# Issuing the stacks of the context keys from GpSimd instead of SyncE

## The edit

The function that issues a stack takes the engine as an argument. The step `kc_parts` moves from SyncE's program into GpSimd's, at the same place of the list, behind GpSimd's own piece of the split. GpSimd waits there for the split and, from the fourth item on, for the matmuls that still read the buffer. The other stacks stay on SyncE.

```diff
+        def stack_parts(eng, dst, parts, of_query, split_to, count, done, which=range(PARTS)):
+
+            for part in which:
+                eng.wait_ge(split_to, (count - 1) * SPLIT + PART_AT[part])
+                for other in range(PARTS):
+                    c = part * PARTS + other if of_query else other * PARTS + part
+                    eng.dma_start(dst[c:STACK:BLOCKS], parts[:, part, :]).then_inc(done, 16)
...
-                if kind == "kc_parts":
-
-                    stack_parts(kc_st[n % Q_RING], kc16, False, kc_split, kc_splits(n), kc_stacked[n % Q_RING],
-                                PARTS_OF[k])
...
             pool.wait_ge(e_set, 1)
+            pool.wait_ge(kc_set, Q_RING)
...
                 if turner(n) == "pool":
                     turn_and_split(pool, at, kind, n, k)
+                if kind == "kc_parts":
+                    if n >= Q_RING and k == 0:
+                        pool.wait_ge(pv_done, pv_at(n - Q_RING + 1, 0))
+                    stack_parts(pool, kc_st[n % Q_RING], kc16, False, kc_split, kc_splits(n), kc_stacked[n % Q_RING],
+                                PARTS_OF[k])
```

More of the change, by code:

```diff
@@ L421, in _ @@
             sp.dma_start(row[:], rows.partition_broadcast(P)).then_inc(rows_in, 16)
[L423 to L429, removed]
             sp.wait_ge(kc_set, Q_RING)
@@ L441, in _ @@
                         sp.wait_ge(pv_done, pv_at(n - Q_RING + 1, 0))
-                    stack_parts(q_st[n % Q_RING], q16[n % RING], True, q_split, n + 1, q_stacked[n % Q_RING],
+                    stack_parts(sp, q_st[n % Q_RING], q16[n % RING], True, q_split, n + 1, q_stacked[n % Q_RING],
                                 PARTS_OF[k])
@@ L455, in _ @@
                         sp.wait_ge(pv_done, pv_at(n - RING + 1, 0))
-                    stack_parts(k_st[n % RING], k16, False, k_split, n - SELF * B + 1, k_stacked[n % RING])
+                    stack_parts(sp, k_st[n % RING], k16, False, k_split, n - SELF * B + 1, k_stacked[n % RING])
                 if kind == "turn_max":
```

## What the kernel has to compute

```python
# layer 0, post-norm
q, k, v = heads(x @ Wq.T + bq), heads(ctx @ Wk.T + bk), heads(ctx @ Wv.T + bv)
x = layernorm(softmax(where(mask == 0, -1e9, q @ k.T / sqrt(8))) @ v @ Wo.T + bo + x) * ln_g + ln_b
# layer 1, pre-norm
h = ln(x); q, k, v = rope(h @ sa_wq + sa_bq), rope(h @ sa_wk + sa_bk), h @ sa_wv + sa_bv
x = x + softmax(causal(q @ k.T)) @ v @ sa_wo + sa_bo
h = ln(x); q, k, v = rope(h @ ca_wq + ca_bq), rope(ctx @ ca_wk + ca_bk), ctx @ ca_wv + ca_bv
x = x + softmax(q @ k.T) @ v @ ca_wo + ca_bo
return x + gelu(ln(x) @ fc1_w + fc1_b) @ fc2_w + fc2_b
```

## Baseline

| what | value |
|---|---|
| median of three runs | 448.86 us (447.75 to 450.48) |
| profiled execution, its time and its span | 447.64 us, 445.9 us |
| busy: PE, DVE, ACT, POOL | 364.5, 283.4, 287.6, 202.6 us |
| chain that ended last | PE 40%, ACT 21%, DVE 17%, POOL 7%, issue 6%, DMA 5%, SPq 3% |
| context stacks on SyncE's queue | x72, 19.2 KB each, issue 612 ns at the median |

### Profiler output for the unedited kernel

How to read it: one execution, slowest core, us unless ns; L and a number is a source line. 1 busy time by engine, 2 the same in 40 slices (tenths; PEclk the granted TensorE clock), 3 DMA queues, 4 the chain that set the end, 5 groups by cost and what they waited for, 6 DMA issues and landing times.

```text
span 445.9 us, 7831 instructions
## 1 busy us (share of the span) xinstructions
PE 364.5 (82%) x2864; PEld 189.7 (43%) x2864; DVE 283.4 (64%) x651; ACT 287.6 (65%) x427; POOL 202.6 (45%) x259
## 2 busy tenths in 40 slices
PE   4077988587777879998999979998889789988776
PEld 2044444152333444543445524554435345533554
DVE  3175888999789989972598428875246670730320
ACT  6882654564653446688857746668988888586452
POOL 8212645723869837482755343527531270110220
PEclk9996999898999989999999989999999999996999
DMA  6364522032021202101310121201202121000001
GB/s 196 110 203 122 191 97 73 7 106 91 27 92 50 72 4 71 39 2 47 123 49 2 47 65 44 70 17 46 68 16 90 40 82 42 29 4 1 24 1 48
DMA packets 36738, 27.97 MB, mean 63 GB/s; under 512 B 12495, under 2 KB 35727, under 8 KB 36444
## 3 DMA queue, kind: packets, MB, share of 16 engines
q1 hardware_dynamic: 36700, 27.47, 20.7%
HBM read 5.53 MB, written 1.05 MB: 15 GB/s over the span
## 4 chain that ended last, share of the span: by engine, by line
PE 40%; ACT 21%; DVE 17%; POOL 7%; issue 6%; DMA 5%; SPq 3%; ACTq 0%; DVEq 0%; POOLq 0%
PE ps_o L916 10%; ACT e L615 8%; PE ps_v L855 7%; PE ps_e L881 6%; DVE negm L742 5%; DVE e L715 4%; ACT rot L578 4%; SPq L429 3%; DMA q_flat<-m_tr 3%; PE ps_v L949 3%; PE ps_e L890 2%; PE ps_v L930 2%; PE ps_e L941 2%; PE ps_v L861 2%; ACT hat L627 2%
## 5 line engine op out<-in xcount | busy, mean ns | idle before, releaser
L615 ACT ACTIVATE e<-ps_e 77x1024 f32<-77x1024 f32 (+2 forms) x192 | 147.6, 805 | 67.6 <-PE ps_e L881 25.7
L742 DVE TENSOR_REDUCE negm<-ps_v 128x6 f32<-128x462 f32 (+5 forms) x272 | 154.6, 615 | 50.5 <-PE ps_v L855 27.3
L916 PE MATMUL ps_o<-e,v_st 128*32 128x512 f32 (+3 forms) x768 | 84.5, 513 | 5.8 <-DVE e L715 3.3
L855 PE MATMUL ps_v<-k_flat,q_flat 125*128 125x512 bf16 (+3 forms) x256 | 60.8, 309 | 10.3 <-DVE negm L742 5.9
L538 POOL TENSOR_SCALAR_AFFINE_SELECT e<-e 128x256 f32<-128x256 f32 x96 | 38.9, 413 | 46.8 <-ACT e L615 45.8
L881 PE MATMUL ps_e<-q_flat,k_flat 128*128 128x512 bf16 (+3 forms) x256 | 54.5, 302 | 4.7 <-ACT e L615 1.7
L505 POOL TENSOR_TENSOR rstd<-var,minus_half 128x4 f32<-128x4 f32 x16 | 19.2, 1200 | 69.9 <-DVE var L677 69.5
L531 POOL TENSOR_TENSOR e<-e,weight_t 77x1024 f32<-77x1024 f32 x15 | 37.3, 2494 | 27.5 <-ACT e L615 27.5
L368 POOL TENSOR_TENSOR rot<-rot,tab 128x512 f32<-128x512 f32 (+1 forms) x24 | 26.5, 1124 | 40.0 <-ACT rot L578 40.0
L861 PE MATMUL ps_v<-causal,ident 128*128 128x128 bf16 (+2 forms) x176 | 43.9, 250 | 0.0
L855 PEld LDWEIGHTS ps_v<-k_flat,q_flat 125*128 125x128 bf16 x256 | 22.8, 100 | 43.3 <-DVE negm L742 24.5
(11 more groups left out here) (117 smaller groups left out, 536.1 us busy)
## 6 DMA issues: line engine op xcount, KB each, us to landing
q_flat<-q SPq DMA_DIRECT2D x108, 128.0 KB
k_flat<-k SPq DMA_DIRECT2D x36, 128.0 KB
kc_flat<-kc SPq DMA_DIRECT2D x72, 19.2 KB
w<-in_weights SPq DMA_DIRECT2D x1, 1088.0 KB, 5.2
h_tr<-in_x_t SPq DMA_DIRECT2D x4, 256.0 KB, 3.2
resb<-in_x SPq DMA_DIRECT2D x4, 256.0 KB, 5.1
tab<-in_rope SPq DMA_DIRECT2D x1, 1024.0 KB, 7.8
out<-res SPq DMA_DIRECT2D x4, 256.0 KB, 2.3
```

Source lines behind the costliest of these rows:

```text
L615: act.activation(e[0:keys, place % 2, 2 * u:2 * u + 2, 0:cols], ps_e[0:keys, E_AT[at] % E_RING, :, 0:cols], ACT.Exp).then_inc(e_done, 1)
L742: dve.tensor_reduce(negm[n % RING][:, t, h:h + heads], src[:, 0:heads * keys].rearrange("p (h k) -> p h k", h=heads), AX_X, ALU.max, negat ...
L855: ins = pe.matmul(dst[:, m * keys:(m + 1) * keys], queries[0:M_ROW, h + m, t * P:(t + 1) * P], rhs, start=(m == 0 and a != LAYER0), stop=( ...
L916: ins = pe.matmul(ps_o[32 * j:32 * j + 32, S - cols:S], v_st[n % RING][:, at_v:at_v + 32], e[:, place % 2, j, 0:cols], start=first, stop=l ...
```

## A guess before measuring

Bounds: at the start the tensor engine's wait for the second entry's key stack, in the middle GpSimd's cuts of the self-attention exponentials. Sum 3 + 8 - 3 = 8 us slower: 457 us, range 448 to 469.

## Timing with the edit

The kernel now needs 2.9% more time.

The changed kernel takes 463.85 us at the median of four runs (458.90 to 466.02), the kernel before beside it 449.09 us. The ratio is 1.0288, with an interval of 1.0246 to 1.0331: about 2.9% or 13 us slower. The ratio goes by the undisturbed runs alone, while the profiled execution of the changed kernel (466.02 us, a span of 464.2) is the slowest of the four, at a lower mean clock (0.937 against 0.969 before), and the delays read from its trace add up to 18.3 us and not to 13.

What follows compares the result with a forecast made beforehand.

Steps and rivals of the forecast that it cites:

- That SyncE was seldom the last to release anything: Whole kernel: the 72 issues, 47 us in all at 0.65, leave an engine that is seldom the last to release anything.
- The price of an issue on GpSimd: At all 72 moved issues: 0.65 us as lower bound, twice that as upper, 1.0 us likeliest; nine hold GpSimd 9 us.
- The start, 3 us: Second batch entry's context keys: last six issues wait for GpSimd's own subtraction, so stack and scores come about 3 us later.
- The stacks that fall among cuts and weightings: Fourth entry of layer 0, first two of cross layer: issues hold GpSimd 3 then 6 us; 2, 3 and 3 us lost.
- The 3 us back at the maxima of the cross layer: Cross layer, 353.15 us: the transfer of the maxima no longer follows nine issues on SyncE, on the path, 3 us gained.

## Afterwards

### Why the prediction was right, and where it missed

The forecast was slower, 457 us with a range of 448 to 469; measured were 463.85 us at the median and a ratio of 1.0288. Direction and range held, the loss was half as large again as forecast (13 us against 8), and several terms were wrong. That the time fell into the range, which reached down to no change at all, was in part luck: the price of an issue was put too high and a relief too large, while a stack that cost time was left out.

**The main cause.** GpSimd issues the stacks in its own program, nine transfers in some 5.4 us, and what stands behind them comes late: the weighting of layer 0's exponentials, the cuts of the self-attention's, the row additions. The waits that moved with the step are not it: GpSimd idled 1.9 us in all ahead of the 72 issues. With all stacks left on SyncE and GpSimd merely filling scratch memory for about as long at the same places, without any transfer, the kernel took 458.06 us, 2.0% (1.6 to 2.5%) over before, out of the 2.9% of the change. VectorE was busy for 282.9 us there against 283.4 before, so the fills did not act by slowing it. The wait that shows it is that of the matmuls with the values for GpSimd: 0.7 us in all before, 5.1 with the change, 4.4 with the fills, and again 0.7 when GpSimd issued its nine transfers only after its last work, where the time was that of before (ratio 1.0007).

**That SyncE was seldom the last to release anything: held.** Its share of the chain was 3% before and 2% after. The Trainium skill (Perfetto Trace Analysis, DMA Optimizations) says that balancing transfers over the issuing engines may help if the making of descriptors is the bottleneck. The trace agrees with the condition: it was not the bottleneck here, and moving 72 of the issues lost 13 us.

**The price of an issue on GpSimd: missed.** It was put at 1.0 us, between 0.65 and 1.3. It measured 594 ns at the median and 609 on average, below the lower bound and no more than SyncE's 612. So the cost is not that GpSimd issues slowly; it is that an issue on GpSimd takes the place of its work, where SyncE had none.

**The start, 3 us: nearly right in size (2.2), wrong in its reason.** The stack of the second batch entry was to land late because of longer issues and of GpSimd's own subtraction, which stands between the first three issues and the last six. But from ScalarE's first piece of the split to the end of the last issue it took 6.16 us before (29.56 to 35.72) and 6.23 after (30.47 to 36.70). What came instead: ScalarE reached that piece 0.91 us later, since GpSimd's subtraction for the queries stood behind the nine issues of the first stack (17.99 instead of 17.08 us); and the last transfer, counted from its issue, took 3.09 instead of 1.91 us to land, as the chains have it, before and then after:

```profile
35.11 1.91 DMA kc_flat<-kc
```

```profile
36.11 3.09 DMA kc_flat<-kc
```

The Trainium skill (DMA: Bandwidth & Descriptors, Latency and other measured facts) gives about 0.6 us to the first byte for transfers issued from SyncE or ScalarE and about 1 us for GpSimd's. The trace agrees in sign, with 1.2 us in this pair.

**The stacks that fall among cuts and weightings (layer 0's fourth and the first two of the cross layer), 2 + 3 + 3 us: right in kind, uneven in size.** At the second cross stack six issues of 3.5 us together became a wait of 2.4 us, so some 1.1 us were hidden where 2 had been counted. The first cross stack cost a wait of 1.25 us at one matmul, the second 2.43 at one and 0.73 at another. The prediction left out layer 0's third stack, whose nine issues put the first weighting, and with it the first matmul with the values, 1.7 us further behind (1.8 with fills in their place). Another 1.3 us went right behind it. In the changed kernel's trace the tensor engine's granted clock between 46 and 54 us was then 0.91 on average instead of 1.00 of its upper level of 2.4 GHz, and single matmuls of 512 columns took 0.63 us instead of 0.38; but with only layer 0's stacks moved the clock there was 1.00, and the same 1.3 us came as a wait of 1.75 us for VectorE's weighting, where it had been 0.28. So this loss does not hang on the clock. At the fourth stack the loss took a route that no term had: GpSimd's row additions, pushed back by the issues, no longer ran beside two of VectorE's weightings (together 6.78 us before, 4.36 after) and met VectorE's chain of small operations for the maxima instead, for a net 1.5 us (with the fills the same stack cost 1.3).

**The 3 us back at the maxima of the cross layer: failed.** The transfer of the maxima did leave earlier against its surroundings (15.2 us later than before, where the work around it was 16.1 us later), and the wait that it ended was 1.08 us and not 3: the scores for the exponentials no longer waited for it. But the scores just ahead read the very stack that had been moved, and that landed later: the wait for it went from 0.51 to 2.86 us. A row addition of GpSimd's, 1.28 us long, had come between the third and the fourth issue, and from the start of the last issue to the first score it took 3.2 us instead of 2.0. And the 1.08 us were lost again: behind the longer wait the granted clock was 0.79 on average over 8 us instead of 1.00, in the changed kernel's trace and in that with the large loads held back. The term took one relief into account and not what the moved work itself was needed for.

**What the runs leave open.** With only layer 0's stacks moved the kernel took 456.48 us (1.1% slower), with only the first two of the cross layer 456.24 (1.1%). The remaining two were not run alone; the 0.6 to 0.7% left for them is a difference, which the wait of 2.86 us fits. About 4 us of the 13 are beyond what the fills cost. The traces place part of them where the tensor engine waits for a stack to land: with the fills the first score of the second entry came 0.4 us later and not 2.2, and the wait at the third cross stack stayed at 0.52 us. No run moves those two stacks alone, so that the later landing is the cause is not shown.

Not all of the delay in the traces belongs to a stack. From the third entry's maxima to the first cross stack, a stretch without any of the moved issues, the changed kernel's trace lost 3.5 us; with only layer 0's stacks moved the trace gained 0.8 there, and with GpSimd issuing only after its last work, at a ratio of 1.0007, it lost 3.3. So these 3.5 us are not shown to come from the change. In the one trace with two cross stacks moved, 4.2 us were lost ahead of them and 3.9 at them. That a queue used only at the end costs nothing was shown; how much of those 4.2 us is the scatter of single executions was not.

That SyncE sends the 2 MB of weights and tables 6.8 us earlier, into the third stack, looked like a cause and is none: held back until that stack had landed, they landed in 4.9 us again and the kernel still took 462.64 us (ratio 1.0246, against 1.0288 with intervals that overlap).

### What to carry to other kernels

A transfer has a price on the engine that issues it, here 0.6 us, and on a compute engine that price was paid in program order by all that followed. Before moving issues off a queue, ask of the profile whether that queue ends waits (here 3% of the chain), and what stands behind the new place: behind six issues of 0.6 us four cuts of 0.4 us had piled up here, and the matmuls waited 2.4 us. To test such a move, hold the engine for the same time without the transfers, and make the transfers where the engine is free; the two runs together tell the holding from the moving.

### What the hardware showed that was not expected

Some small VectorE operations became several times longer next to GpSimd's issues and row additions. VectorE's timeline of the changed kernel at the fourth stack (GpSimd issues from 89.51 to 93.12 us and adds rows from 93.14 to 95.64):

```profile
91.06 1.14 DVE L751 CAST m_all<-negm 128x64 bf16<-128x64 f32 x1
92.23 2.28 DVE L752 TENSOR_TENSOR mrest<-negm,m_all 128x64 f32<-128x64 f32 x1
94.55 1.15 DVE L753 CAST m_all<-mrest 128x64 bf16<-128x64 f32 x1
95.74 0.23 DVE L754 TENSOR_TENSOR m_all<-mrest,m_all 128x64 bf16<-128x64 f32 x1
```

The first three took 0.20, 0.23 and 0.20 us before, with GpSimd idle. With six fills in the place of the six issues, at the same distance, they took 0.20, 0.23 and 0.23; with idle transfers issued there, and no stack moved, 1.14, 2.28 and 1.15 again. So issues lengthened them there, and fills of about the same length did not. It is not so for every operation: of all that VectorE ran beside the 72 issues, only the first two of these and a subtraction for the keys at 365.27 us (1.65 us instead of 0.24, beside a row addition) were longer by more than 0.2 us than before.

The Trainium skill (SBUF — State Buffer, Who interferes with whom) describes an exclusive lock on a pair of ports that GpSimd and VectorE share, under which whichever starts second waits for the whole instruction. The trace agrees for the third operation, which begins within the second addition and ends 0.1 us behind its end (95.64). The second began 0.9 us ahead of the first addition and still ended 0.1 us behind its end (94.43), which that order does not explain; for the first, during issues, the trace shows 1.14 us and no more than that.

Some of SyncE's issues were lengthened too while GpSimd issued (1.54 and 1.27 us instead of 0.61, two of the nine of the first stack, with idle transfers on GpSimd), but at the third cross stack of the same run none was, and single long ones of 1.3 and 2.4 us at about 30 us also came in two runs in which GpSimd had not issued anything yet; no run here tells why.
